# Four layers of graph attention on one chip: more heads turned by DMA in the third attention, and two homes for what the DMA reads

## The chip, the cores and the metric

The kernel runs on the eight cores of one Trainium2 chip. Each core computes one element of the batch, all with the same program, and no core speaks to another. The time is that of the slowest core, in microseconds of the device. The median of three runs of the kernel before is 553.21 us (550.93 to 554.54).

## The reference

Four layers follow one another on `x` (8 x 1024 x 256) with an adjacency matrix `adj` (8 x 1024 x 1024). Layers 0, 2 and 3 are attentions with 8 heads of 32; layer 1 is a graph attention with one head; layer 2 has a feed-forward block with a hidden width of 1024 behind its attention. The last attention, the one that the change touches most, is

```python
q = (x @ Wq.T + bq).reshape(b, n, H, DK).transpose(0, 2, 1, 3)      # k and v alike
logits = jnp.einsum('bhqd,bhkd->bhqk', q, k) / np.sqrt(DK)
logits = logits + jnp.log(jnp.clip(adj, ADJ_MIN, None))[:, None, :, :]
attn = jax.nn.softmax(logits, axis=-1)
out = jnp.einsum('bhqk,bhkd->bhqd', attn, v)
out = out.transpose(0, 2, 1, 3).reshape(b, n, d) @ Wo.T + bo
return _layer_norm(x + out, gamma, beta)
```

The first attention adds `log(adj + 1e-9)` to its logits and returns the attended values plus `x`.

## The kernel before

The program calls the three attentions 0, 1 and 2 (layers 0, 2 and 3). Each works through 64 units. A **unit** is one head for 128 queries against all 1024 keys, a 128 x 1024 tile in f32. Eight units are a **group** (two query tiles by four heads), so there are 8 groups, and two groups, even and odd, are a pair: heads 0 to 3 and heads 4 to 7 of the same two query tiles. In a group, `u % 4` is the head, so units 0 and 4 of a group hold its first head and units 1 and 5 its second.

Each engine has a loop over steps `s`, written out by hand; what an engine does in step `s` comes in a fixed order, and nothing overtakes. For unit `u`:

- TensorE makes the scores in two banks of PSUM (`scores`, line 954), one step ahead, when the unit two before has been read.
- VectorE adds the logarithm of the adjacency, finds the minimum and writes the tile to one of four slots of `probs`, or to a fifth home (`biased`, line 1441). Units that go by DMA have one more small VectorE operation, the lift (line 1446).
- ScalarE takes the exponential in place (line 1291).
- Three steps later (`LAG`) the tile is turned, keys onto partitions. On most units TensorE does it with eight transposes in two halves (`turn_probs`, line 963), through a ring of three PSUM banks. ScalarE copies the first half of each to `pt` (line 1255), VectorE the second (line 1498), save for the units with `u % 16 == 9` of attentions 1 and 2, of which ScalarE copies both (`turned_owner`).
- For the units that `by_dma` names, GpSimd splits the tile into a high and a low half in f16 instead (`split_unit`, lines 821 and 826), and SyncE issues a DMA transpose for each half into `pt` (`sp_turn_unit`, line 438). Both halves lie in one home per attention, `split_p`; GpSimd may write the next unit's high half when the DMA has read this unit's, and the low half likewise. Before, these are the units with `u % 4 == 0`, in attention 1 those of odd groups alone.
- From step 8 x group + 12 on TensorE multiplies the turned weights of a group with the values, in four blocks of two key tiles in steps 12, 14, 15 and 17 of that group's count (first-head units by three f16 products, line 970; the others in f32, line 1039). It waits ahead of the first block for all copies of the group and all of its DMA transposes.
- In attentions 1 and 2 a product with `Wo` follows each pair (line 1078), at `s` = 28, 44, 60 and at the end; VectorE adds it to `x` (line 1491).

SyncE's queue takes the transposes, and the loads of adjacency tiles behind them (`pair_done`), in one written order. In attention 2 a loaded tile is clipped by GpSimd (`clip`, line 784) at four places between splits; then ScalarE takes its logarithm.

## Time and profile before

| | |
|---|---|
| median of 3 runs | 553.21 us (550.93 to 554.54) |
| span of the profiled execution | 550.1 us on its slowest core; 545.1 to 550.1 on the eight |
| PE busy | 509.7 us, 93% of the span |
| DVE, ACT, POOL busy | 456.1 (83%), 427.9 (78%), 289.7 us (53%) |
| DMA engines | 46.4% of 16 engines' span for the queue that the kernel issues to |
| shares of the chain that ended last | PE 61%, DVE 17%, ACT 13%, issue 6%, DMA 2%, POOL 0% |

The span runs from the first to the last instruction of a core; no time of its own is given for the profiled execution beside it, so the run times are 0.8 to 4.4 us above this span. PE is TensorE, PEld its weight loads, DVE VectorE, ACT ScalarE, POOL GpSimd, SP SyncE; SPq is SyncE's DMA queue. A busy share says how full an engine is; the chain of waits says which of them the end depends on. In rows in order of time, the first number is the start from the beginning of the span, the second the duration; what stands in brackets is the idle time before it and who ended it.

### The profile page before, as it was taken

To read this page: it belongs to the slowest core of one execution; us is meant where nothing else is said; L and a number is where in the kernel's file an instruction comes from. 1 tells how busy PE (TensorE), PEld (TensorE's weight loads), DVE (VectorE), ACT (ScalarE), POOL (GpSimd) and SP (SyncE) were. 2 spreads that over 40 slices of the span, in tenths; PEclk is the share of its full clock that TensorE was granted. 3 is DMA by queue.
4 is the path that set the end of the run, shared out by engine and by line. 5 is a ranking of instruction groups with operands and counts; after the bars stand their busy time and mean duration, and the time that the engine had idled before them with its cause. 6 is when DMAs were issued, how large, how long until landed. Compare 5 with 4: busy or idle time off the path is not lost.

```text
span 550.1 us, 11738 instructions; the slowest of 8 cores (545.1 to 550.1 us)
## 1 busy us (share of the span) xinstructions
PE 509.7 (93%) x4410; PEld 344.5 (63%) x4410; DVE 456.1 (83%) x894; ACT 427.9 (78%) x740; POOL 289.7 (53%) x207
## 2 busy tenths in 40 slices
PE   7888999999998998889999999899998899999994
PEld 4455666666667874656666676546956566666663
DVE  3698999999759866999989999584249998999977
ACT  4478999998738846899999998586248999999970
POOL 5254458586842217987666706527214466664431
PEclk9998999999999999999999999999999999999998
DMA  7695776857626402715250613400028385843532
GB/s 202 163 204 123 221 165 93 199 97 186 86 87 203 140 32 91 177 39 114 40 117 10 96 52 73 138 3 1 1 77 192 77 155 79 152 77 60 77 59 76
DMA packets 102807, 58.25 MB, mean 106 GB/s; under 512 B 86720, under 2 KB 93632, under 8 KB 102624
## 3 DMA queue, kind: packets, MB, share of 16 engines
q1 hardware_dynamic: 102624, 57.45, 46.4%
q8 instruction: 35, 0.57, 0.4%
q14 instruction: 20, 0.16, 0.1%
q0 software_dynamic: 128, 0.07, 0.1%
HBM read 25.97 MB, written 1.05 MB: 49 GB/s over the span
## 4 chain that ended last, share of the span: by engine, by line
PE 61%; DVE 17%; ACT 13%; issue 6%; DMA 2%; SPq 0%; POOL 0%; DVEq 0%; POOLq 0%; ACTq 0%
PE bank_tr L963 19%; PE bank_sc L528 11%; PE bank_sc L954 9%; PE bank_o L1039 9%; DVE probs L1441 7%; ACT probs L1291 5%; PE bank_o L970 5%; ACT pt L1255 2%; PE bank_tr L1078 2%; PE bank_sc L1175 2%; DVE pt L631 2%; PE bank_sc L1172 1%; DVE pt L1498 1%; DMA k_cat<-pt 1%; DMA pt<-in_w_first 1%
## 5 line engine op out<-in xcount | busy, mean ns | idle before, releaser
L1291 ACT ACTIVATE probs<-probs,low_units 128x1024 f32<-128x1024 f32 x168 | 192.6, 1147 | 16.7 <-DVE low_units L1441 14.1
L1441 DVE CUSTOM_DVE_ANT_0 probs<-bank_sc,ring_adj 128x1024 f32<-128x1024 f32 x168 | 203.0, 1215 | 2.4 <-PE bank_sc L954 2.0
L963 PE MATMUL bank_tr<-ident,probs 128*128 128x128 f32 x1248 | 170.0, 277 | 13.3 <-ACT pt L1255 5.9
L963 PEld LDWEIGHTS bank_tr<-ident,probs 128*128 128x128 f32 x1248 | 140.7, 141 | 58.7 <-issue 20.9
L954 PE MATMUL bank_sc<-k_cat,q_cat 96*128 96x512 f16 (+1 forms) x384 | 112.5, 382 | 8.5 <-DVE low_units L1441 5.8
L1498 DVE COPY pt<-bank_tr 128x512 f32<-128x512 f32 x144 | 99.0, 687 | 20.9 <-PE bank_tr L963 18.6
L1255 ACT ACTIVATE pt<-bank_tr 128x512 f32<-128x512 f32 x168 | 97.8, 589 | 16.3 <-PE bank_tr L963 15.8
L1039 PE MATMUL bank_o<-pt,v_sb 128*32 128x256 f32 x1216 | 100.4, 384 | 0.0
L970 PE MATMUL bank_o<-pt,v_parts 128*32 128x256 f16 x480 | 65.0, 274 | 1.7 <-ACT pt L1255 1.7
L970 PEld LDWEIGHTS bank_o<-pt,v_parts 128*32 128x32 f16 x480 | 40.7, 96 | 31.9 <-issue 27.7
L954 PEld LDWEIGHTS bank_sc<-k_cat,q_cat 96*128 96x128 f16 (+1 forms) x384 | 34.5, 98 | 28.7 <-DVE low_units L1441 11.1
L1039 PEld LDWEIGHTS bank_o<-pt,v_sb 128*32 128x32 f32 x1216 | 39.3, 109 | 10.1 <-issue 6.1
L821 POOL TENSOR_SCALAR staged<-probs 128x1024 f16<-128x1024 f32 x12 | 12.5, 1045 | 49.8 <-ACT probs L1291 49.8
L572 ACT ACTIVATE pt<-bank_sc,vec 128x512 f16<-128x512 f32 x24 | 16.5, 688 | 22.0 <-PE bank_sc L528 22.0
L1291 ACT ACTIVATION_READ_ACCUMULATOR probs<-probs,low_units 128x1 f32 x168 | 32.2, 192 | 0.0
L841 POOL TENSOR_TENSOR small<-small,vec 128x4 f32<-128x4 f32 (+3 forms) x8 | 7.3, 909 | 44.4 <-DVE small L1569 44.4
L631 DVE TENSOR_TENSOR pt<-pt 128x512 f16<-128x512 f32 x24 | 19.7, 836 | 10.7 <-ACT pt L580 10.4
L858 POOL TENSOR_TENSOR x_sb<-x_sb,rows 128x512 f32<-128x512 f32 x12 | 15.6, 1319 | 21.1 <-PE bank_sc L514 16.4
L826 POOL TENSOR_TENSOR staged<-spare,staged 128x1024 f16<-128x1024 f32 x12 | 25.7, 2145 | 1.8
L826 POOL TENSOR_TENSOR staged<-probs,staged 128x1024 f16<-128x1024 f32 x12 | 25.7, 2142 | 1.6
L821 POOL TENSOR_SCALAR staged<-spare 128x1024 f16<-128x1024 f32 x12 | 12.6, 1046 | 26.2 <-ACT spare L1291 26.2
L579 ACT ACTIVATE pt<-bank_sc,vec 128x512 f16<-128x512 f32 x21 | 15.2, 725 | 14.3 <-PE bank_sc L528 9.0
(147 smaller groups left out, 808.0 us busy)
## 6 DMA issues: line engine op xcount, KB each, us to landing
ring_adj<-in_adj SPq DMA_DIRECT2D x32, 512.0 KB, 6.4
q_cat<-pt SPq DMA_DIRECT2D x30, 128.0 KB, 2.9
staged<-in_w_late SPq DMA_DIRECT2D x15, 256.0 KB, 4.8
k_cat<-pt SPq DMA_DIRECT2D x18, 128.0 KB, 2.3
k_cat<-pt SPq DMA_DIRECT2D x9, 256.0 KB, 4.0
x_sb<-in_x_rows SPq DMA_DIRECT2D x1, 1024.0 KB, 7.6
rows<-in_rows SPq DMA_DIRECT2D x1, 896.0 KB, 8.5
pt<-in_w_first SPq DMA_DIRECT2D x3, 256.0 KB, 6.5
```

The source lines that it names most:

```text
L528: last = pe.matmul(out, lhs(l, c), rhs(r, c), start=(k == 0), stop=(k == len(steps) - 1))
L631: dve.tensor_tensor(lo, whole, hi, ALU.subtract).then_inc(v_lo, 1)
L821: pool.tensor_scalar(hi, whole, 1.0, 0.0, ALU.mult, ALU.add).then_inc(p_hi, 1)
L826: pool.tensor_tensor(lo, whole, hi, ALU.subtract).then_inc(p_split, 1)
L954: last = pe.matmul(bank_sc[:, 2 * (u % 2) + h2, :], q_cat[0:rows, h, tile * P:(tile + 1) * P], k_cat[0:rows, h, h2 * HALF:(h2 + 1) * HALF] ...
L963: last = pe.transpose(bank_tr[:, turn.bank((*key, i)), q * P:(q + 1) * P], src[:, (4 * i + q) * P:(4 * i + q + 1) * P], ident[:, :])
L970: return pe.matmul(bank_o[0:HD, :], v_parts[:, v_part, m, group % 2, :], pt_parts[:, group % 2, :, p_part, m, :].rearrange("p (n j) q -> p ...
L1039: last = pe.matmul(bank_o[32 * j:32 * j + 32, :], v_sb[:, m, h * HD:(h + 1) * HD], pt[:, group % 2, :, m, :].rearrange("p (n j) q -> p n j ...
L1255: act.activation(dst, bank_tr[:, turn.bank(key), :], ACT.Copy).then_inc(turn_free["act"], 1)
L1291: act.activation(probs_slot(a, s), probs_slot(a, s), ACT.Exp, scale=-1.0, bias=lift_slot(s) if by_dma(a, s) else low_slot(s), accum_out=su ...
L1441: dve.tensor_tensor_reduce(probs_slot(a, u), bank_sc[:, 2 * (u % 2):2 * (u % 2) + 2, :], ring_adj[:, tile % 4, :], -1.0, BIG, ALU.add, ALU ...
L1498: dve.tensor_copy(dst, bank_tr[:, turn.bank(key), :].rearrange("p (m n) -> p m n", n=P)).then_inc(turn_free["dve"], 1)
```

## The change

`by_dma` takes a table of heads by attention and group: in attention 2's odd groups the units of the first two heads go by DMA, four a group and not two. That adds 8 units to the 40 that go by DMA: 9, 13, 25, 29, 41, 45, 57 and 61 of attention 2. The unit of which ScalarE copies both halves becomes `u % 16 == 10`, in attentions 1 and 2. Every attention has two homes for f16 halves, used in turn, so GpSimd waits for the DMA that read the unit before last. Four of attention 2's units write a sixth place of 128 x 1024 in the memory of `w_down`. The values' f16 halves of attention 2 hold two heads each. SyncE's loads of adjacency tiles come behind unit 13 of a pair, not 12. The clip is a minimum with 3.0e38 and a maximum with 1e-8 in one instruction, not a maximum alone.

```diff
@@ -97,23 +97,31 @@
...
+DMA_HEADS = ((1, 1), (0, 1), (1, 2))
+def dma_heads(a, group):
+    return DMA_HEADS[a][group % 2]
 def by_dma(a, u):
-    return u % 4 == 0 and (a != 1 or u // 8 % 2 == 1)
+    return u % 4 < dma_heads(a, u // 8)
...
-def dma_home(u):
-    return u // 4 % 2, u // 8 % 2
-def dma_count(a, u):
-    return 16 * sum(dma_home(v) == dma_home(u) for _, v in DMA_UNITS[:DMA_NTH[a, u]])
+def split_buffer(nth):
+    return (nth - 1) % 2
+def split_turned(nth):
+    return 16 * ((nth + 1) // 2)
@@ -126,7 +134,7 @@
...
-    return "act" if a and u % 16 == 9 else "dve"
+    return "act" if a and u % 16 == 10 else "dve"
@@ -335,11 +343,17 @@
...
     var_eps, rstd = small[:, 224:232], small[:, 232:240]
-    low_units = sb("low_units", [P, 8])
-    v_parts = sb("v_parts", [P, 2, NT, 2, HD], F16)
-    late_bytes = staged[:, 1:3, :].rearrange("p i n -> p (i n)")
-    split_p = [home.bitcast(F16).rearrange("p (s n) -> p s n", s=2)
-               for home in (w_o_both[:, :, :, :].rearrange("p a c n -> p (a c n)"), late_bytes, late_bytes)]
+    low_units = sb("low_units", [P, 12])
+    v_small = sb("v_parts", [P, 2, NT, 2, HD], F16)
+    v_parts = [v_small, v_small, w_down[:, 0].rearrange("p f n -> p (f n)").rearrange(
+        "p (s m g x) -> p s m g x", s=2, m=NT, g=2)]
+    late_bytes = staged[:, 1:3, :].rearrange("p i n -> p (i n)").bitcast(F16)
+    split_p = [[home.rearrange("p (s n) -> p s n", s=2) for home in pair] for pair in (
+        (w_o_both[:, :, :, :].rearrange("p a c n -> p (a c n)").bitcast(F16),
+         rows[:, 2:6, :].rearrange("p i n -> p (i n)").bitcast(F16)),
+        (late_bytes, w_qkv[0][:, 0:2].rearrange("p i s c n -> p (i s c n)")),
+        (late_bytes, w_up[:, 0].rearrange("p c n -> p (c n)")))]
+    more_probs = w_down[:, 1].rearrange("p f n -> p (f n)").bitcast(F32)
     pt_parts = flat.bitcast(F16).rearrange("p (b u s m q) -> p b u s m q", b=2, u=8, s=2, m=NT)
@@ -396,33 +410,38 @@
...
+    def slot_of(a, u):
+        return PROBS + u % 4 if u % 8 == 4 or (u % 8 == 5 and by_dma(a, u)) else u % PROBS
     def probs_slot(a, u):
-        if u % 8 == 4:
+        slot = slot_of(a, u)
+        if slot == PROBS:
             return qkv_bytes[:, 0:N] if a == 0 else spare[:, :]
-        return probs[:, u % PROBS, :]
-    def low_slot(u):
-        at = u % PROBS if u % 8 != 4 else PROBS
+        return more_probs if slot > PROBS else probs[:, slot, :]
+    def low_slot(a, u):
+        at = slot_of(a, u)
         return low_units[:, at:at + 1]
-    def lift_slot(u):
-        at = PROBS + 1 + u // 4 % 2
+    def lift_slot(a, u):
+        at = PROBS + 2 + 2 * (u // 4 % 2) + u % 4
         return low_units[:, at:at + 1]
-    def before_in_slot(u):
-        return u - (8 if u % 4 == 0 else 4)
+    def before_in_slot(a, u):
+        return max((v for v in range(u) if slot_of(a, v) == slot_of(a, u)), default=-1)
...
-        return u % 8 == (1 if by_dma(a, u // 8 * 8) else 0)
+        return u % 8 == dma_heads(a, u // 8)
...
-        group, (n, b) = u // 8, dma_home(u)
+        group, b, nth = u // 8, u // 8 % 2, DMA_NTH[a, u]
         if group >= 2:
@@ -434,8 +453,9 @@
...
         for part, split in enumerate((p_hi, p_split)):
-            sp.wait_ge(split, DMA_NTH[a, u])
-            sp.dma_start_transpose(pt_parts[:, b, u % 8, part], split_p[a][:, part]).then_inc(turned_in[part][n][b], 16)
+            sp.wait_ge(split, nth)
+            sp.dma_start_transpose(pt_parts[:, b, u % 8, part], split_p[a][split_buffer(nth)][:, part]
+                                   ).then_inc(turned_in[part][split_buffer(nth)], 16)
@@ -726,9 +746,10 @@
...
             sp_stack_rest(sp, 3)
-            for u in range(0, UNITS, 4):
-                sp_turn_unit(sp, 2, u)
-                if u % 16 == 12 and u < 32:
+            for u in range(UNITS):
+                if by_dma(2, u):
+                    sp_turn_unit(sp, 2, u)
+                if u % 16 == 13 and u < 32:
                     pair_done(2, u // 16)
@@ -781,7 +802,7 @@
...
                 pool.wait_ge(adj_in[i % 4], 16 * (i // 4 + 1))
-                pool.tensor_scalar(tile, tile, ADJ_MIN, None, ALU.max).then_inc(p_clip, 1)
+                pool.tensor_scalar(tile, tile, BIG, ADJ_MIN, ALU.min, ALU.max).then_inc(p_clip, 1)
@@ -811,27 +832,26 @@
...
-                nth, whole, (hi, lo) = DMA_NTH[a, u], probs_slot(a, u), (split_p[a][:, part] for part in range(2))
-                before = [v for b, v in DMA_UNITS[:nth - 1] if b == a][-1:]
+                nth, whole = DMA_NTH[a, u], probs_slot(a, u)
+                hi, lo = (split_p[a][split_buffer(nth)][:, part] for part in range(2))
                 pool.wait_ge(a_exp, exps_before[a] + u + 1)
-                for v in before:
-                    n, b = dma_home(v)
-                    pool.wait_ge(turned_in[0][n][b], dma_count(a, v))
-                    pool.wait_ge(p_split, nth - 1)
+                if nth > 2:
+                    pool.wait_ge(turned_in[0][split_buffer(nth)], split_turned(nth - 2))
+                    pool.wait_ge(p_split, nth - 2)
                 pool.tensor_scalar(hi, whole, 1.0, 0.0, ALU.mult, ALU.add).then_inc(p_hi, 1)
-                for v in before:
-                    n, b = dma_home(v)
-                    pool.wait_ge(turned_in[1][n][b], dma_count(a, v))
+                if nth > 2:
+                    pool.wait_ge(turned_in[1][split_buffer(nth)], split_turned(nth - 2))
                 pool.wait_ge(p_hi, nth)
...
-                heads = v_sb[:, :, :].rearrange("p m (g x) -> p m g x", g=2)[:, :, :, 0:HD]
+                heads = v_sb[:, :, :].rearrange("p m (g x) -> p m g x", g=2)[:, :, :, 0:HD * max(DMA_HEADS[a])]
+                hi, lo = (v_parts[a][:, part] for part in range(2))
                 pool.wait_ge(turn_free["dve"], turn.nth[turn.index[(a, "V", V_PIECES - 1)]])
-                pool.tensor_scalar(v_parts[:, 0], heads, 1.0, 0.0, ALU.mult, ALU.add).then_inc(p_v, 1)
+                pool.tensor_scalar(hi, heads, 1.0, 0.0, ALU.mult, ALU.add).then_inc(p_v, 1)
                 pool.wait_ge(p_v, 2 * a + 1)
-                pool.tensor_tensor(v_parts[:, 1], heads, v_parts[:, 0], ALU.subtract).then_inc(p_v, 1)
+                pool.tensor_tensor(lo, heads, hi, ALU.subtract).then_inc(p_v, 1)
@@ -921,12 +941,14 @@
...
                 add_row(pair, R_BO[2])
-            for n in range(2 * GROUPS):
-                split_unit(2, 4 * n)
-                if n == 0:
+            CLIP_BEHIND = {16: 4, 20: 5, 32: 6, 36: 7}
+            for u in range(UNITS):
+                if by_dma(2, u):
+                    split_unit(2, u)
+                if u == 0:
                     split_v(2)
-                if n in (4, 5, 8, 9):
-                    clip(3 * NT + 4 + (4, 5, 8, 9).index(n))
+                if u in CLIP_BEHIND:
+                    clip(3 * NT + CLIP_BEHIND[u])
             reciprocal_std(5, 0, 4)
@@ -964,11 +986,11 @@
...
-            def weigh_parts(group, m, term):
+            def weigh_parts(a, group, j, m, term):
                 v_part, p_part = TERMS[term]
-                return pe.matmul(bank_o[0:HD, :], v_parts[:, v_part, m, group % 2, :],
-                                 pt_parts[:, group % 2, :, p_part, m, :].rearrange("p (n j) q -> p n j q", n=2)[:, :, 0, :],
+                return pe.matmul(bank_o[HD * j:HD * j + HD, :], v_parts[a][:, v_part, m, group % 2, HD * j:HD * j + HD],
+                                 pt_parts[:, group % 2, :, p_part, m, :].rearrange("p (n j) q -> p n j q", n=2)[:, :, j, :],
                                  start=(m == 0 and term == 0), stop=(m == NT - 1 and term == 2), skip_group_check=True)
@@ -1021,28 +1043,27 @@
...
                                 pe.wait_ge(turn_free[owner], turned_by(a, group, owner))
-                            if by_dma(a, 8 * group):
-                                for v in (8 * group, 8 * group + 4):
-                                    n, b = dma_home(v)
-                                    for part in range(2):
-                                        pe.wait_ge(turned_in[part][n][b], dma_count(a, v))
+                            of_group = [DMA_NTH[a, v] for v in range(8 * group, 8 * group + 8) if by_dma(a, v)]
+                            for nth in of_group[-2:]:
+                                for part in range(2):
+                                    pe.wait_ge(turned_in[part][split_buffer(nth)], split_turned(nth))
                             if group == 0:
...
                         for m in tiles:
-                            if by_dma(a, 8 * group):
-                                weigh_parts(group, m, 0)
-                            for j in range(by_dma(a, 8 * group), HG):
+                            for j in range(dma_heads(a, group)):
+                                weigh_parts(a, group, j, m, 0)
+                            for j in range(dma_heads(a, group), HG):
                                 h = HG * g + j
...
                                     start=(m == 0), stop=(m == NT - 1), skip_group_check=True)
-                            if by_dma(a, 8 * group):
-                                weigh_parts(group, m, 1)
-                                last = weigh_parts(group, m, 2)
+                            for term in (1, 2):
+                                for j in range(dma_heads(a, group)):
+                                    last = weigh_parts(a, group, j, m, term)
                         if NT - 1 in tiles:
@@ -1439,11 +1460,11 @@
...
                 dve.tensor_tensor_reduce(probs_slot(a, u), bank_sc[:, 2 * (u % 2):2 * (u % 2) + 2, :],
-                                         ring_adj[:, tile % 4, :], -1.0, BIG, ALU.add, ALU.min, low_slot(u)
+                                         ring_adj[:, tile % 4, :], -1.0, BIG, ALU.add, ALU.min, low_slot(a, u)
                                          ).then_inc(v_low, 1)
...
                     dve.wait_ge(v_low, v_low_before[a] + u + 1)
-                    dve.tensor_scalar(lift_slot(u), low_slot(u), LIFT, None, ALU.add).then_inc(v_lift, 1)
+                    dve.tensor_scalar(lift_slot(a, u), low_slot(a, u), LIFT, None, ALU.add).then_inc(v_lift, 1)
```

## Rows read from the trace of the kernel before

**Rows 1.** Busy time by engine in four stretches: length, busy (instructions), clock, DMA share, GB/s

```profile
418.00:448.11 30.11, 26.50 (x223) 17.48 (x221) 28.62 (x55) 28.84 (x52) 16.80 (x12) 1.00 0.62 112
448.11:462.15 14.04, 13.86 (x140) 8.96 (x138) 13.68 (x27) 13.74 (x26) 11.91 (x7) 1.00 0.70 133
462.15:477.86 15.71, 15.52 (x148) 10.59 (x146) 13.96 (x28) 14.44 (x27) 6.55 (x5) 1.00 0.58 128
491.88:507.57 15.69, 15.51 (x147) 10.59 (x146) 14.86 (x32) 14.42 (x27) 6.54 (x5) 1.00 0.36 70
```

**Rows 2.** Chain of waits of the whole span: start us, us on the chain, what

```profile
436.13 0.81 ACT pt L1255 x2
...
465.41 1.84 PE bank_tr L1078 x8
...
469.86 0.21 PE bank_o L970
...
470.86 0.54 PE bank_sc L954 x2
...
472.39 1.02 PE bank_tr L963 x8
...
476.16 1.04 PE bank_tr L963 x8
...
477.86 1.18 DVE probs L1441
...
479.11 0.60 PE bank_sc L954 x2
```

**Rows 3.** Groups of instructions, 462.15 to 491.88: count, busy us, mean ns, idle before

```profile
L963 PE MATMUL bank_tr<-ident,probs 128*128 128x128 f32 x96 | 12.8, 276 | 0.0
```

**Rows 4.** VectorE in order of time: start us, us, instruction, idle before it

```profile
464.77 0.08 DVE L1441 DVE_READ_ACCUMULATOR2_ANT low_units<- 128x1 f32 x1
464.89 0.15 DVE L1446 TENSOR_SCALAR low_units<-low_units 128x1 f32<-128x1 f32 x1
...
467.36 0.69 DVE L1491 TENSOR_TENSOR x_sb<-x_sb,bank_tr 128x512 f32<-128x512 f32 x1 [1.09 <-PE bank_tr L1078]
...
491.27 0.69 DVE L1498 COPY pt<-bank_tr 128x512 f32<-128x512 f32 x1
```

**Rows 5.** ScalarE in order of time

```profile
464.56 1.06 ACT L1255 ACTIVATE pt<-bank_tr 128x512 f32<-128x512 f32 x2
...
467.72 0.60 ACT L1255 ACTIVATE pt<-bank_tr 128x512 f32<-128x512 f32 x1 [0.70 <-PE bank_tr L963]
...
476.78 0.60 ACT L1255 ACTIVATE pt<-bank_tr 128x512 f32<-128x512 f32 x1 [0.19 <-PE bank_tr L963]
```

**Rows 6.** GpSimd in order of time

```profile
449.52 2.76 POOL L784 TENSOR_SCALAR ring_adj<-ring_adj 128x1024 f32<-128x1024 f32 x1 [0.69 <-DMA ring_adj<-in_adj]
...
526.27 1.04 POOL L821 TENSOR_SCALAR staged<-spare 128x1024 f16<-128x1024 f32 x1 [4.29 <-ACT spare L1291]
527.47 2.14 POOL L826 TENSOR_TENSOR staged<-spare,staged 128x1024 f16<-128x1024 f32 x1
```

**Rows 7.** The DMA transposes (line 438), 410 to 545 us

```profile
DMA to landing us min/median/max: 3.0/3.1/5.5
```

**Rows 8.** GpSimd tensor_scalar forms of the whole span, by shape

```profile
L784 POOL TENSOR_SCALAR ring_adj<-ring_adj 128x1024 f32<-128x1024 f32 x8 | 22.4, 2806 | 1.1 <-DMA ring_adj<-in_adj 0.7
...
L803 POOL TENSOR_SCALAR ring_adj<-ring_adj 128x1024 f32<-128x1024 f32 x8 | 8.4, 1052 | 0.6
```

**Rows 9.** TensorE weigh block with four f32 heads, second attention, in order of time

```profile
247.79 1.07 PE L1039 MATMUL bank_o<-pt,v_sb 128*32 128x256 f32 x16
```

**Rows 10.** Tail: ScalarE's exponential of unit 61, TensorE's last group

```profile
527.65 1.14 ACT L1291 ACTIVATE probs<-probs,low_units 128x1024 f32<-128x1024 f32 x1
...
536.52 0.27 PE L970 MATMUL bank_o<-pt,v_parts 128*32 128x256 f16 x1 [0.83 <-ACT pt L1255]
```

**Rows 11.** Who waited for whom on GpSimd, 65 to 138 us (first attention)

```profile
POOL w_o_both L821 <- DMA pt<-w_o_both: 12.2, 4, 7.8
```

6 lines of the change are left out of this document (3 added, 3 removed).

## The prediction

> **What bounds the kernel now.** I read the page first: three engines are near full and the chain is mostly TensorE's. The change acts almost only in the third attention, so I took the busy times of that attention in stretches that begin at like places [rows 1]. A pair of groups repeats every 29.7 us: one stretch of 14.04 us, one of 15.71. In the short one TensorE (13.86), VectorE (13.68) and ScalarE (13.74) are equally full. The long one holds the two units that leave TensorE, the product with `Wo` (1.84 us on the chain [rows 2]) and TensorE busy for 15.52, with VectorE at 13.96 (14.86 where row statistics fall in it) and ScalarE at 14.44. The long stretch is TensorE's, so the added heads stand in the right half. The first pair (30.11 us) is another matter: TensorE is busy for 26.50 only, ScalarE for 28.84.
>
> Next the chain of waits [rows 2], to see which transposes are on it. TensorE leads from the `Wo` product (465.41) to the transposes of unit 31 (476.16 to 477.20). Unit 29's (472.39, 1.02 us) are in it, unit 25's are not: at the head of a stretch the chain goes from TensorE through VectorE's copy and its biased sum (477.86, 1.18 us) back to scores at 479.11, and the transposes of unit 25 (33 in the stretch shown) lie beside that detour of 1.9 us.
>
> **The parts.** *TensorE, transposes.* Eight units fewer, at 12.8/12 = 1.07 us each [rows 3], is 8.5 us of work, but only what is on the chain counts. Per odd group the first unit's (25, 41, 57) is worth 0, since the detour through VectorE stays: cover is there, and were it gone the work would be gone too. The second unit's is worth at most 1.02 us. Then VectorE and ScalarE must follow. VectorE loses two copies (25's were ScalarE's; it loses 29's and 26's, which goes to ScalarE) and has 1.09 us of idle before its `Wo` sum [rows 4]; it follows. ScalarE loses two copies of unit 25 ahead of the `Wo` product, 1.06 us for both [rows 5], where it then idles 0.70 us for TensorE, so nothing comes of it. Behind that it gains a copy (26) and loses one (29), and from 467.72 to 476.78 it works with 0.19 us idle at the end: ScalarE is late next. I take 0.7 us for the second unit, between 0.2 (ScalarE stays as it is) and 1.02.
>
> *The first odd group.* There the chain is ScalarE's, with unit 9's two copies on it for 0.81 us [rows 2]. They go: 0.8 us, and unit 13 gives 0.7 as above.
>
> *The tail.* Units 57 and 61. Before, TensorE begins the last group's block at 536.52, after an idle 0.83 us for a copy [rows 10]. Without unit 61's transposes it could come some 1.4 us sooner. But now the block waits for the DMA of unit 61. GpSimd starts unit 60 at 526.27 and is done with it at 529.6 (1.04 and 2.14 us and the gaps, 3.34 us a unit [rows 6]); unit 61's exponential starts at 527.65 [rows 10] and is done by 528.9, so it waits for GpSimd; its low half is done at 533.0, and a transpose lands 3.1 us after issue, 3.0 to 5.5 [rows 7]: 536.1. Since unit 60 is itself about 0.5 earlier and unit 61 about 0.5 later (the copy of 58), I take a start at 536.0, a gain of 0.5, between 1.4 (the DMA free) and -2.0 (5.5 us to land).
>
> *Lifts.* Eight more small VectorE operations; one is 0.15 us and moves the next sum from 464.77 to 465.04, 0.27 us against 0.08 for the read-out alone [rows 4]. For the second units it lies before the idle 1.09 us, free. For units 25, 41 and 57 it lies in the short stretch, where VectorE's copy (491.27) follows TensorE by 0.03 us and the next sum follows the copy; there I charge 0.27 each, 0.8 in all. For unit 9 ScalarE is the slower one: 0.
>
> *Weighing.* Two heads take three f16 products each and two take f32. A block of two key tiles takes 1.00 us on the chain with one f16 head (469.86 to 470.86 [rows 2]) and 1.07 with none, modelled ends included [rows 9]. Columns of different heads work beside each other, so two f16 heads cost 0; if they did not overlap, six products of 0.107 us (half of the 0.21 between f32 passes) would add 0.64 us to each of 16 blocks, 10 us. Issue alone (20 products and not 18 in 1.00 us) gives 0.11 a block, 1.8 us in all. I take 0, by the nearer row, and keep 1.8 for the range.
>
> *GpSimd, SyncE, DMA.* Eight more splits at 3.34 us are 26.7 us on an engine that is idle for 9 of 15.7 us in the long stretch [rows 1]. In one steady pair: unit 24 from 459.5, 25 to 466.2, 28 from its exponential at 466.8 to 470.1, 29 to about 473.4. Its transpose lands by 476.5 and the block that reads it starts, shifted, at about 478.8: 2.3 us of slack, which covers the splits. Sixteen more DMA transposes fit: DMA engines are busy for 0.36 to 0.70 [rows 1]. SyncE's adjacency loads come behind unit 13's low half, some 2 us later than now; GpSimd's clip already waited 0.69 us for that load [rows 6] and will hold unit 20's split about 3 us, which has until the third group's block, some 4 us after its landing. The values' split doubles (about 1.8 us more at the start, before unit 4's). Cost of all: 0 while that slack stands.
>
> *Two homes.* In the first attention GpSimd waited 12.2 us for transposes that read the one home, four times [rows 11]. These go. Nobody waited for GpSimd there (0% of the chain), so it is worth 0; a gain would need TensorE to wait for a DMA ahead of a block, and no row has that. In the third attention the second home is what allows units 8 and 9 back to back.
>
> *The owner's move* in the second attention shifts one copy by a unit, from ahead of an idle to behind it: 0, between -0.2 and 0.2 in each of its four pairs.
>
> *Clip.* GpSimd's maximum alone takes 2.81 us on this tile, two operators (multiply, add) 1.05 [rows 8]. Minimum and maximum in one has no row: bounds are 1.05 and 5.6 (each operator at the single one's price). I take 1.05, as the form with two immediates is the nearest. It is off the chain: 0. The Trainium skill ("GPSIMD Engine Reference", "Elementwise — side-by-side cycle accounting") gives a best loop of about 1.8 cycles an element, an estimate of 1.5 us for this tile; the trace has both less and more, and the sum is the same by it.
>
> **The sum.** First odd group 0.8 + 0.7; two steady ones 2 x 0.7; tail 0.5; lifts -0.8: a gain of 2.6 us. The profiled span of 550.1 would be 547.5. The median before stands 3.1 above that span, so I forecast 553.2 - 2.6 = 550.6 us. Its own range: 549.2 (1.02 for each of three second units, 0.4 more in the tail) to 553 (0.2 each, weighing 0.11 in part of the blocks).
>
> **The rivals.** *TensorE's whole saving comes through* (chance 0.13): VectorE gets ahead during the `Wo` product and the detour shrinks. The 1.09 us idle speaks for it, the fixed order against it. All 8.5 us less 0.8 for lifts: 545.5.
>
> *Nothing moves* (0.19): ScalarE sets the pace in each odd group (0.2 us each) and the DMA of unit 61 gives back the tail. The full ScalarE in [rows 5] speaks for it. 0.8 + 0.8 - 0.8 - 0.5 = 0.3: 552.9.
>
> *The clip is slow* (0.07): were it 5.6 us, six splits (20.0) and two clips (11.2) in a pair are 31.2 us against 29.7. GpSimd becomes the bound: with the late load, unit 29's half is done about 5 us later than above, and TensorE waits about 3 us ahead of the block, in the two pairs that have clips. 6 less 2.6 is a loss of 3.4: 556.6. It decides from about 3.5 us a clip. That the maximum alone is slower than two operators shows that GpSimd has slow forms; that both operators are immediates speaks against it. By the Trainium skill, same page and section, data-dependent branching costs about 12 cycles an element; a clip that branched would then take 10 us, an estimate, and the loss would be larger.
>
> *The DMA is late* (0.10): with sixteen more transposes in the queue, those beside adjacency loads take 5.5 us and more [rows 7], the block ahead of which TensorE waits loses 1 to 3 us in four groups, 2.6 is eaten and more: 556, and 559 or more in a third of this case.
>
> *The two f16 heads don't overlap* (0.04): 10 - 2.6 gives 560.6.
>
> **How the numbers follow.** The likeliest case has 0.47. The range takes it in with "nothing moves", reaches half of the whole saving's case below and half of the slower ones above (some 0.18 stays out), and holds the bounds of weighing (1.8) and of the tail (2.0): 546.0 to 555.0. A measurement of this kernel tells about 1%, 5.5 us, from no change. Faster by more than 1% (below 547.7): the whole saving, and 0.05 of the likeliest case where more comes through than I see, 0.18. Slower by more than 1% (above 558.7): non-overlap and a third of the late DMA and part of the slow clip, 0.08. Within 1%: 0.74.
>
> **What would show it.** In the profile after: the third attention's long stretch near 15.0 us with TensorE busy about 13.4 in it and the short one near 14.3; VectorE and ScalarE named in the chain where unit 29's transposes stood; weigh blocks of 1.0 us; clips of 1.05 us; in the tail a wait for a DMA ahead of the last group's first block; no GpSimd wait for a DMA in the first attention. It is wrong if TensorE waits for transposes in the steady pairs, if the long stretch falls below 14.5 us or stays above 15.5, or if the first two attentions change their length by more than 0.5 us.

## The result, and the profile after

The changed kernel takes **550.32 us** (median of 13 runs), the kernel before beside it on the same chip 551.38 (13 runs): a ratio of **0.9959, with a 95% interval of 0.9940 to 0.9979**, a gain of 2.3 us (1.2 to 3.3) where 2.6 were forecast. Some runs of either kernel fall into a slower state at a lower clock (three of 13 here, one before); the medians count them, the ratio and the gain do not. Its profiled execution has a span of 546.1 us, against 550.1 before. That the number fits does not mean that its terms do. Several are off, and a loss that no term spoke of ate what they had left out.

The page of the changed kernel. Line numbers are some 21 higher than in the rows of before: 963 is 985 (transposes), 970 and 1039 are 992 and 1060 (weighing in f16 and f32), 954 is 976 (scores), 1255 and 1498 are 1276 and 1519 (the copies), 1291 is 1312 (exponential), 1441 is 1462 (biased sum), 821 and 826 are 841 and 845 (GpSimd's splits).

```profile
span 546.1 us, 11716 instructions; the slowest of 8 cores (541.7 to 546.1 us)
...
PE 503.8 (92%) x4378; PEld 339.4 (62%) x4378; DVE 450.5 (82%) x894; ACT 423.5 (78%) x732; POOL 301.8 (55%) x223
...
PE 60%; DVE 18%; ACT 10%; issue 7%; DMA 3%; SPq 1%; POOL 0%; DVEq 0%; POOLq 0%; ACTq 0%
...
L992 PE MATMUL bank_o<-pt,w_down 128*32 128x256 f16 x288 | 27.7, 287 | 2.0 <-DMA pt<-w_up 2.0
```

The last row is new. It holds all 288 f16 products of the third attention (192 before, 96 for the second heads), whose value halves now lie in `w_down`, and on this core TensorE waits there once, 2.0 us, for a DMA transpose. The next view gives busy times by engine in stretches that begin at the biased sums of units 0, 19, 27, 35, 43 and 51 of the third attention, on core 1, with the columns of [rows 1]. The first begins 0.2 us early. The first of [rows 1] begins 3 us behind the sum of unit 0 (418.00 against 415.03), so these two are not to be compared; the later ones are cut at like places:

```profile
411.83:443.73 31.90, 27.62 (x231) 18.19 (x230) 30.45 (x61) 29.37 (x52) 23.33 (x16) 1.00 0.79 145
443.73:457.99 14.26, 13.72 (x148) 8.90 (x145) 13.75 (x28) 14.24 (x27) 9.73 (x7) 1.00 0.94 171
457.99:472.63 14.64, 13.58 (x132) 8.86 (x131) 12.83 (x26) 12.86 (x25) 12.15 (x9) 1.00 0.83 152
472.63:486.68 14.05, 13.86 (x148) 8.83 (x145) 13.72 (x28) 14.03 (x27) 9.05 (x7) 1.00 0.66 142
486.68:501.33 14.65, 13.59 (x132) 8.86 (x131) 13.63 (x31) 12.88 (x25) 11.80 (x9) 1.00 0.98 132
```

The long stretch went from 15.67 to 14.65 us, by 1.02 us, all of a unit's transposes, where 0.7 us was forecast; no engine is full in it any more (TensorE 13.6, VectorE 12.8, ScalarE 12.9). The short one stayed at 14.05. GpSimd's work in the long one nearly doubled, from 6.55 to 12.15 us, and nothing waited for it.

**What one core doesn't show.** I measured the same distances on all eight cores. "First" is from the biased sum of unit 0 to that of unit 19, "short" 19 to 27, "long" 27 to 35, "tail" from the biased sum of unit 63 to the start of VectorE's last row.

| us | before, all cores | after, six cores or three | after, the other cores |
|---|---|---|---|
| second attention, units 0 to 19 | 34.48 | 33.99 | 33.99 |
| first | 33.07 | 31.69 (six) | 33.26, 33.32 |
| short behind it | 14.05 | 14.24 to 14.29 (six) | 14.03 |
| long | 15.67 | 14.65 | 14.65 |
| units 51 to 63 | 22.43 | 22.22 | 22.22 |
| tail | 16.53 | 16.26 to 16.39 (three) | 17.79 to 17.87 (five) |
| whole third attention | 131.47 | 127.75 to 130.79 over the eight | |

Before, the eight cores agreed within 0.03 us. Now they are 3.0 us apart, and the kernel's time is that of the slowest. TensorE in order of time shows why, at its first f16 product of the last group, on core 7 and then on core 0:

```profile
528.05 0.29 PE L992 MATMUL bank_o<-pt,w_down 128*32 128x256 f16 x2 [1.95 <-DMA pt<-w_up]
...
530.82 0.29 PE L992 MATMUL bank_o<-pt,w_down 128*32 128x256 f16 x2 [1.97 <-DMA pt<-w_up]
```

and the busy times of the 6 us behind, core 7 and core 0 (TensorE's clock is the third column from the end):

```profile
528.16:534.16 6.00, 5.44 (x88) 3.87 (x86) 4.06 (x11) 0.39 (x1) 0.76 (x1) 1.00 0.01 3
...
530.92:536.92 6.00, 5.63 (x82) 3.43 (x80) 2.45 (x7) 0.38 (x1) 0.75 (x1) 0.72 0.01 3
```

The same wait, 1.95 and 1.97 us. Behind it core 7 keeps a granted clock of 1.00, which is 2.4 GHz, and has a tail of 16.28 us. Core 0's clock falls to a mean of 0.72, that is part of the 6 us at 1.2 GHz, and its tail is 17.87: **1.6 us lost to the clock after a wait for a DMA**. The Trainium skill ("TensorE: Matmul & The Clock Gate", "What's actually happening") has these two levels, the lower one for an engine that has stood idle; the trace agrees as to the levels.

The first group has the same pattern. TensorE in order of time there, core 0 and then core 1, and below it the busy times of four us, again core 0 and core 1:

```profile
431.66 0.60 PE L976 MATMUL bank_sc<-k_cat,q_cat 96*128 96x512 f16 x2 [1.20 <-DVE low_units L1462]
...
432.09 0.60 PE L976 MATMUL bank_sc<-k_cat,q_cat 96*128 96x512 f16 x2 [1.20 <-DVE low_units L1462]
```

```profile
432.00:436.00 4.00, 4.00 (x31) 2.86 (x30) 2.19 (x6) 2.91 (x6) 3.70 (x4) 0.57 0.69 132
...
432.00:436.00 4.00, 3.91 (x40) 2.84 (x41) 3.22 (x9) 3.84 (x8) 3.85 (x3) 1.00 0.71 137
```

With a unit of transposes less ahead of them, both cores wait 1.20 us for VectorE; one goes on at 1.00, the other at 0.57, and takes 33.32 us for the stretch instead of 31.69. At the same place of the kernel before, the wait was 0.33 us (core 1), and all eight cores kept 1.00:

```profile
434.91 0.60 PE L954 MATMUL bank_sc<-k_cat,q_cat 96*128 96x512 f16 x2 [0.33 <-DVE low_units L1441]
```

### The profile page after: what moved, and what is told of

Read it like the earlier page. It is cut to its first block, busy times and chain, and to the rows that moved or that the text cites. A ratio compares the mean times of both kernels' runs of the same rounds, so it can differ in the third digit from the quotient of the medians.

```text
span 546.1 us, 11716 instructions; the slowest of 8 cores (541.7 to 546.1 us)
## 1 busy us (share of the span) xinstructions
PE 503.8 (92%) x4378; PEld 339.4 (62%) x4378; DVE 450.5 (82%) x894; ACT 423.5 (78%) x732; POOL 301.8 (55%) x223
## 4 chain that ended last, share of the span: by engine, by line
PE 60%; DVE 18%; ACT 10%; issue 7%; DMA 3%; SPq 1%; POOL 0%; DVEq 0%; POOLq 0%; ACTq 0%
PE bank_tr L985 19%; PE bank_sc L548 10%; PE bank_sc L976 9%; PE bank_o L1060 9%; DVE probs L1462 8%; PE bank_o L992 5%; ACT probs L1312 4%; PE bank_sc L1196 2%; DVE pt L1519 2%; PE bank_tr L1099 2%; PE bank_sc L1193 2%; DMA pt<-in_rows 2%; DVE pt L651 2%; ACT pt L1276 1%; DMA ring_adj<-in_adj 1%
## 5 line engine op out<-in xcount | busy, mean ns | idle before, releaser
L1462 DVE CUSTOM_DVE_ANT_0 probs<-bank_sc,ring_adj 128x1024 f32<-128x1024 f32 x164 | 198.2, 1216 | 7.4 <-PE bank_sc L976 7.2
L985 PE MATMUL bank_tr<-ident,probs 128*128 128x128 f32 x1184 | 162.1, 278 | 12.1 <-ACT pt L1276 5.1
L985 PEld LDWEIGHTS bank_tr<-ident,probs 128*128 128x128 f32 x1184 | 134.5, 142 | 54.9 <-issue 19.2
L1276 ACT ACTIVATE pt<-bank_tr 128x512 f32<-128x512 f32 x160 | 93.6, 591 | 18.1 <-PE bank_tr L985 17.5
L1519 DVE COPY pt<-bank_tr 128x512 f32<-128x512 f32 x136 | 93.4, 687 | 15.7 <-PE bank_tr L985 14.9
L992 PE MATMUL bank_o<-pt,v_parts 128*32 128x256 f16 x288 | 38.9, 274 | 0.8 <-ACT pt L1276 0.8
L992 PEld LDWEIGHTS bank_o<-pt,v_parts 128*32 128x32 f16 x288 | 24.4, 96 | 18.7 <-issue 16.4
L592 ACT ACTIVATE pt<-bank_sc,vec 128x512 f16<-128x512 f32 x24 | 16.5, 686 | 19.9 <-PE bank_sc L548 19.9
L992 PE MATMUL bank_o<-pt,w_down 128*32 128x256 f16 x288 | 27.7, 287 | 2.0 <-DMA pt<-w_up 2.0
L831 POOL TENSOR_TENSOR ring_adj<-ring_adj,col_row 128x1024 f32<-128x1024 f32 x8 | 19.0, 2374 | 16.2 <-ACT col_row L1268 16.0
L841 POOL TENSOR_SCALAR w_o_both<-probs 128x1024 f16<-128x1024 f32 x8 | 8.4, 1047 | 33.1 <-ACT probs L1312 33.1
```

Source lines behind the costliest of these rows:

```text
L841: pool.tensor_scalar(hi, whole, 1.0, 0.0, ALU.mult, ALU.add).then_inc(p_hi, 1)
L985: last = pe.transpose(bank_tr[:, turn.bank((*key, i)), q * P:(q + 1) * P], src[:, (4 * i + q) * P:(4 * i + q + 1) * P], ident[:, :])
L992: return pe.matmul(bank_o[HD * j:HD * j + HD, :], v_parts[a][:, v_part, m, group % 2, HD * j:HD * j + HD], pt_parts[:, group % 2, :, p_par ...
L1276: act.activation(dst, bank_tr[:, turn.bank(key), :], ACT.Copy).then_inc(turn_free["act"], 1)
L1462: dve.tensor_tensor_reduce(probs_slot(a, u), bank_sc[:, 2 * (u % 2):2 * (u % 2) + 2, :], ring_adj[:, tile % 4, :], -1.0, BIG, ALU.add, ALU ...
L1519: dve.tensor_copy(dst, bank_tr[:, turn.bank(key), :].rearrange("p (m n) -> p m n", n=P)).then_inc(turn_free["dve"], 1)
```

## The experiments

Ten runs were made. Ratios are to the kernel before on the same chip.

**The owner's move alone.** The second attention was 0.5 us shorter, at the edge of what the prediction allowed. Kernel before, with

```
-    return "act" if a and u % 16 == 9 else "dve"
+    return "act" if a and u % 16 == (10 if a == 1 else 9) else "dve"
```

> The kernel before with one edit: in the second attention the unit of which ScalarE copies both halves is u % 16 == 10 and not 9. Theory A (ScalarE is the bound in the first 19 steps of that attention, and unit 9's second copy lies in its chain ahead of unit 12's exponential, while unit 10's lies behind an idle): the stretch from the first biased sum of the second attention to the twentieth goes from 34.48 us to 33.99, as it did in the changed kernel; nothing else moves; the time falls by 0.5 us. Rival B (those 0.5 us came from the second home, GpSimd no longer blocked): the stretch stays at 34.48. Forecast on record: between -0.2 and 0.2 a pair.

Ratio 0.9979 (0.9958 to 1.0001). Units 0 to 19 of the second attention take 34.00 us on every core, as in the changed kernel, and nothing else moved (33.08, 14.04, 15.67, 16.53). So the 0.5 us is this one copy's. TensorE in order of time, kernel before (core 1):

```profile
244.47 1.06 PE L963 MATMUL bank_tr<-ident,probs 128*128 128x128 f32 x8 [0.38 <-ACT pt L1255]
246.36 1.06 PE L963 MATMUL bank_tr<-ident,probs 128*128 128x128 f32 x8 [0.39 <-ACT o_turned L1274]
```

and the same place in this kernel (core 0), where the second row's wait is gone:

```profile
243.40 1.06 PE L963 MATMUL bank_tr<-ident,probs 128*128 128x128 f32 x8 [0.39 <-ACT pt L1255]
...
244.80 1.06 PE L963 MATMUL bank_tr<-ident,probs 128*128 128x128 f32 x8
```

Before, ScalarE did two copies (at 243.74) ahead of the next exponential and of `o_turned`, for which TensorE waited 0.39 us. Now only one copy stands there, and `o_turned` comes 0.47 us sooner. It happens once, in the first pair, where ScalarE is the late one, not in each of the four.

**Two homes and the clip alone.** Changed kernel, with one head by DMA and the owner as before:

```
-DMA_HEADS = ((1, 1), (0, 1), (1, 2))
+DMA_HEADS = ((1, 1), (0, 1), (1, 1))
-    return "act" if a and u % 16 == 10 else "dve"
+    return "act" if a and u % 16 == 9 else "dve"
```

and the third attention's values split as in the other two.

> The changed kernel without its added heads and without the move of the owner: two homes, the clip as minimum and maximum, the new semaphores and nothing else. Theory A (nobody waits for GpSimd): the waits of GpSimd for the transposes of the first attention are gone, clips take 1.04 us and not 2.8, and every stretch of the three attentions is as before (34.48, 33.07, 14.04 and 15.67 us); time within 0.3 us of before. Rival B: the second home carries part of the gain, the first attention becomes shorter by 0.3 us or more.

Ratio 0.9997 (0.9976 to 1.0019); every stretch as before (34.47, 33.07, 14.04, 15.67, 16.53). GpSimd's waits for a DMA in the first attention are gone and its clips take 1.04 us, and neither is worth anything here: GpSimd was not on the chain.

**Two heads with one home.** Changed kernel, with

```
 def split_buffer(nth):
-    return (nth - 1) % 2
+    return 0
 def split_turned(nth):
-    return 16 * ((nth + 1) // 2)
+    return 16 * nth
...
-                if nth > 2:
-                    pool.wait_ge(turned_in[0][split_buffer(nth)], split_turned(nth - 2))
-                    pool.wait_ge(p_split, nth - 2)
+                if nth > 1:
+                    pool.wait_ge(turned_in[0][split_buffer(nth)], split_turned(nth - 1))
+                    pool.wait_ge(p_split, nth - 1)
```

(the wait for the second half likewise).

> The changed kernel with one home for each attention: GpSimd waits for the DMA of the unit just before. Theory A (with four units in an odd group GpSimd needs the second home): each of the added units waits for a transpose of about 3.1 us behind its neighbour's high half, some 2 us more a unit, so unit 29's low half is done 4 to 6 us later than with two homes; it had 2 to 3 us of slack, so TensorE waits 2 to 4 us ahead of the block that reads it in each of three odd groups and more in the tail: slower than the changed kernel by 6 to 14 us. Rival B (the slack covers it): the odd stretches stay at 14.65 us and only the tail grows, by 2 us.

Ratio 1.0497 (1.0459 to 1.0535), 580.56 us: the direction is theory A's, the size two to five times what I gave it. The chain of waits (start, us on the chain, what), core 1:

```profile
437.95 3.22 DMA pt<-staged
441.18 0.07 issue
441.25 2.15 POOL staged L845
443.40 0.02 issue
443.42 3.18 DMA pt<-staged
446.60 0.07 issue
446.67 2.15 POOL staged L845
448.82 0.02 issue
448.84 3.06 DMA pt<-staged
451.90 0.24 issue
452.14 0.40 PE bank_o L992 x2
```

Each split stands behind the landing of the one before it, each landing behind its split: 5.4 us a unit, three in a row, ahead of TensorE. And TensorE pays twice. The short stretch of this core:

```profile
446.11:466.66 20.55, 16.22 (x148) 10.73 (x145) 14.00 (x28) 14.67 (x26) 13.28 (x9) 0.83 0.75 132
```

Of the 6.5 us by which it is longer than 14.05, TensorE idles for 4.3 (20.55 less 16.22), and the same 148 matmuls that take 13.86 us at clock 1.00 take 16.22 at a mean of 0.83: the clock adds 2.4.

The long stretches stay at 14.65 us; the short ones take 20.0 to 24.0, units 51 to 63 take 28.3 to 30.4, the tail 23.4 to 24.9. So the second home is worth nothing with one head and some 30 us with two. It is what makes the change possible.

**One head in the last odd group.** Changed kernel, with

```
-    return DMA_HEADS[a][group % 2]
+    return 1 if (a, group) == (2, 7) else DMA_HEADS[a][group % 2]
```

> The changed kernel with one head by DMA in the last group (units 57 and 61 are turned by TensorE again). Theory A (the tail is set by the DMA of unit 61: TensorE idles 2.0 us for it, and on half of the cores its clock falls to 0.72 or 0.86 behind that idle): no wait for a DMA in the tail, granted clock 1.00 there, and from the last biased sum to the end 16.5 us on all cores where the changed kernel has 16.3 to 18.3; but the stretch ahead of it loses the second unit's saving, so against the changed kernel the cores at full clock gain 0 to 0.5 us and the others 1 to 1.8; the time, which is that of the slowest core, falls by 1 us. Rival B (the clock falls without the idle too): the spread of the tails stays and the time is the same.

Ratio 0.9924 (0.9899 to 0.9950). The tail is 16.53 us on all eight cores; theory A holds. Without unit 61's DMA to wait for, no core's clock falls there. The first stretch is still 31.69 us on five cores and 33.26 to 33.31 on three, and on four of the five the short stretch behind it now takes 14.5 to 15.4. The program is the changed kernel's up to that point, so this is not the edit's doing. On three of the four (cores 2, 4 and 5) TensorE waits 0.64 to 1.27 us for the DMA transposes of the first odd group; on core 0, which waits 1.49 us, the profile names a copy of ScalarE instead. Cores 0, 1, 4 and 5 wait 0.54 to 0.83 us more for the transposes of group 5, and their units 51 to 63 take 22.6 to 22.9 us. The longest wait that is put down to a DMA at each place (core 2, then core 1):

```profile
447.60 0.29 PE L992 MATMUL bank_o<-pt,w_down 128*32 128x256 f16 x2 [1.27 <-DMA pt<-w_up]
...
504.54 0.29 PE L992 MATMUL bank_o<-pt,w_down 128*32 128x256 f16 x2 [0.83 <-DMA pt<-w_up]
```

**One head in the first odd group, and in both.** Two more kernels make the square complete: one head in groups 1 and 7,

```
+    return 1 if (a, group) in ((2, 1), (2, 7)) else DMA_HEADS[a][group % 2]
```

> The kernel after the change, with one head, not two, by DMA in the first and in the last odd group of the third attention; two heads in groups 3 and 5 alone. Theory A: where one head remains the stretches are those of the kernel before: 33.07 us for the first 19 units on all cores, 16.53 us from the last subtraction to the end, with TensorE's granted clock at 1.00 ahead of them; the steady long stretches stay 14.65 us, 2 x 1.02 us below. No core differs from another by over 1 us in the third attention. Time 0.5 (owner's move) + 2.0 us below the kernel before: ratio 0.995 to 0.996, and 1.0 to 1.4 us above the run with one head in the last group alone on the cores where TensorE kept its clock, level with it on the others. Rival B: the first odd group gives nothing anyway, as it is given back in the next even group (one core of the run before had 31.69 and then 15.39 us): then this kernel is level with the one that has one head in the last group alone, ratio 0.992 to 0.994.

and one head in group 1 alone:

```
+    return 1 if (a, group) == (2, 1) else DMA_HEADS[a][group % 2]
```

> The fourth of the four combinations: one head, not two, by DMA in the first odd group of the third attention; two in groups 3, 5 and 7. Theory A: the loss of the last group is its own (TensorE's 2 us of waiting for the DMA of unit 61 and, on some cores, a lower clock behind it), so from the last subtraction to the end it is 16.3 to 18.6 us, longer than 16.53 on most cores; the first stretch is 33.07 us and the next 14.05 on all cores. The third attention takes 128.9 to 131.3 us, its slowest cores no earlier than the changed kernel's: ratio 0.995 to 0.998. Rival B: the last group's loss needs the idle wait of the first group before it (the clock gate remembers it): then the tail is 16.3 to 16.6 us on all cores and the ratio is 0.992 to 0.994.

| groups with two heads | first | tail | third attention, least to most of the cores | ratio (95%) |
|---|---|---|---|---|
| 1, 3, 5, 7 (the change) | 31.69 or 33.3 | 16.3 to 17.9 | 127.8 to 130.8 | 0.9959 (0.9940 to 0.9979) |
| 1, 3, 5 | 31.69 or 33.3 | 16.53 | 128.1 to 130.1 | 0.9924 (0.9899 to 0.9950) |
| 3, 5, 7 | 33.07 | 16.3 to 18.1 | 129.0 to 130.8 | 0.9954 (0.9927 to 0.9981) |
| 3, 5 | 33.07 | 16.53 | 129.2 to 129.3 | 0.9922 (0.9897 to 0.9947) |

The last group's second head costs the slowest core 0.7 to 1.5 us of third attention (130.8 against 130.1 and 129.3) and 0.3% of the time. The first group's changes the ratio by nothing that shows (0.9959 beside 0.9954, 0.9924 beside 0.9922), though each of these intervals is some 1.4 us wide to either side. For the kernel with 3 and 5 the stretches came as theory A has them and the ratio as rival B has it, level with one head in the last group alone. For the kernel with 3, 5 and 7, theory A: the tail's loss does not need the wait in the first group.

A gain that most cores have and the ratio does not show is one of a maximum. On the cores that keep their clock the first group gains 1.38 us and gives 0.2 back in the next stretch; on the others it costs 0.2; in each execution seen with two heads there, two to five of the eight cores were of the others, and the slowest core sets the time.

**The held VectorE instruction.** In the tail a 128x4 instruction of VectorE took 1.88 us, and began and ended beside GpSimd's last split (VectorE, then GpSimd, changed kernel, core 0):

```profile
525.66 1.88 DVE L1590 TENSOR_SCALAR small<-small 128x4 f32<-128x4 f32 x1
...
525.35 2.16 POOL L845 TENSOR_TENSOR w_up<-w_down,w_up 128x1024 f16<-128x1024 f32 x1
```

The Trainium skill ("SBUF — State Buffer", "SBUF: two separate sides") has an exclusive lock on the ports that GpSimd shares with VectorE's instructions in a two-port mode, under which the later of the two stands until the other's instruction is over; the ends, 527.54 and 527.51, agree. I moved it three units later:

```
-                    if a and s == HALF_FREE - 4:
+                    if a and s == HALF_FREE - (4 if a == 1 else 1):
```

> The kernel after the change, with one instruction of VectorE in the third attention moved: the variance of the first heads is added to its column three units later, behind the splits of unit 61. In the changed kernel this 128x4 instruction takes 1.88 us (core 0) where it took 0.17 before, and it ends where GpSimd's second split of unit 61 ends. Theory A: VectorE is held by GpSimd there, but that is not what ends the tail: TensorE waits 2 us for the DMA of unit 61, which GpSimd's splits set. So the instruction takes about 0.2 us again, TensorE's wait for the DMA stays within 0.3 us of 2.0, and from the last subtraction to the last VectorE instruction it stays 16.3 to 18.3 us; time within 0.5 us of the changed kernel's. Rival B: the held VectorE is the loss of the tail: that stretch falls to 15 to 16.5 us on every core, time 1.0 to 1.8 us below the changed kernel's.

It took 0.16 us (527.86, core 0), and that was all: TensorE waited 1.94 to 2.60 us for the DMA, and the ratio is 0.9966 (0.9943 to 0.9989). The tail was 17.8 to 18.6 us on seven cores and 16.3 on one. Cores 2 and 3 (3 is the one with 16.3) came some 14 us late into the third attention in this execution; the six others all have 17.8 to 18.6. Theory A: the held instruction costs nothing here.

**Two heads in the even groups too.** With one head in the last group,

```
-DMA_HEADS = ((1, 1), (0, 1), (1, 2))
+DMA_HEADS = ((1, 1), (0, 1), (2, 2))
```

> Two heads by DMA in the even groups of the third attention too, one in the last group. TensorE loses another 3 to 4 blocks of transposes of about 1 us, and GpSimd gets two more splits of 3.3 us (clip 1.05, copy 1.05 and subtraction 2.15 are its instructions) in each pair of groups. Theory A: GpSimd becomes the bound: 8 units x 3.2 us of splits and its clips and cuts of about 2 x 1.1 us are 28 us or more against a pair of 28.7 us, with waits between; TensorE waits for transposes by DMA again, steady pairs take 29 to 32 us, time 1 to 8 us above the changed kernel's, GpSimd over 25 us busy per pair. Rival B: what one more block off TensorE gave in odd groups (1.02 us each) it gives here too: short stretches 13.0 us, not 14.03, time 2 to 4 us below the changed kernel's. Rival C: the short stretch is bound by ScalarE (14.03 of 14.05 us busy) and stays at 14.0, time level.

Ratio 1.0177 (1.0136 to 1.0218), 562.86 us, 12 us above the changed kernel: theory A's sign, beyond its size. But rival B's gain is there as well. Core 1, a short stretch and the long one behind it:

```profile
451.56:464.68 13.12, 12.03 (x132) 7.17 (x130) 12.88 (x28) 12.42 (x24) 9.56 (x8) 1.00 1.04 181
464.68:485.39 20.71, 15.20 (x140) 9.74 (x138) 13.01 (x27) 13.24 (x25) 17.16 (x12) 0.84 0.74 140
```

The short stretch fell by 0.93 us to 13.12 on all cores, so it was not ScalarE's (rival C fell). The long one rose to between 19 and 22.4. GpSimd is busy for 26.7 us of this pair's 33.8, not full, so my "GpSimd becomes the bound" is too simple. The chain of waits at its end and after it (same core):

```profile
483.39 1.05 POOL staged L841
...
484.51 6.90 DMA pt<-staged
...
491.49 2.12 POOL w_up L845
...
494.77 2.15 POOL staged L845
```

Splits and transposes go round one after the other, and one transpose here is 6.9 us on the chain; TensorE waited 4.45 us at 471.01 for a DMA and ran at a mean of 0.84 of the clock. The number of homes, GpSimd and the queue bound it together; which of them first was not taken apart.

**The change once more.** Unchanged, beside the three kernels above (one head in 1 and 7, the moved instruction, the even groups):

> The kernel after the change, unchanged, on the chip that the other kernels of this call run on, so that its time and its spread from core to core are seen twice. Theory A: TensorE's clock is at 0.6 to 0.7 behind the idle waits of the first odd group and of the last on some cores and not on others, and which cores these are is not fixed: the stretches are 31.7 or 33.3 us and 16.3 to 18.3 us again, on other cores. Rival B: it is a trait of the cores: cores 0 and 3 alone are long in the first stretch again, cores 0, 2, 3, 4 and 5 in the last. Ratio to the kernel before 0.994 to 0.998 in both.

Ratio 0.9959 (0.9938 to 0.9979), theory A: first stretches of 31.7 us now on cores 1, 2 and 7 and of 33.2 to 33.3 on the rest, tails of 16.3 to 16.9 on 2, 3 and 7, of 17.8 to 17.9 on 0, 1, 4 and 5. Core 6 waited 2.69 us, ran the 6 us around the end of that wait at 0.51 and took 19.99. So it is not a trait of a core.

The profiled executions with two heads in the last group and two homes (four) have 32 tails. TensorE waited 1.9 to 2.7 us for the DMA in all; 23 show a clock of 0.73 or less behind it. The seven executions with one head in that group (the kernel before among them) have 56 tails, all of 16.52 to 16.54 us. The length of the wait does not decide: one core waited 2.52 us and kept 1.00.

**The better version.** Groups 3 and 5 alone, once more, in more rounds:

> The kernel with two heads in groups 3 and 5 alone once more, in five rounds, as the version that may beat both kernels. Theory A: its ratio to the kernel before is 0.9922 again, within 0.990 to 0.995: 2 x 1.02 us for the two second units, 0.5 us for the owner's move in the second attention, the rest from the spread of the cores; third attention 129.2 us on all cores. Rival B: its gain over the changed kernel (0.9959) was chance, ratio 0.995 to 0.997.

Ratio 0.9934 (0.9909 to 0.9959), 547.81 us; third attention 129.2 to 129.3 us on all cores: theory A, though the interval alone reaches into rival B's range. On each of the two chips its runs are about 1.4 us below those of a kernel with two heads in the last group (means 548.4 and 549.8; 548.0 and 549.3); taken together that is 1.4 us, give or take 0.8, an estimate from the spread of these runs. It is the best of what ran, level with the kernel that keeps two heads in group 1.

## Why the prediction was right, and where it was not

**The second unit's transposes: right mechanism, undersized.** The forecast took 0.7 us of at most 1.02 because "ScalarE is late next". It was 1.02 each time. In [rows 5] ScalarE looked pressed with 0.19 us of idle, but at the head of that stretch it stood 0.70 us waiting for TensorE; with TensorE sooner it moved up, and busy for 12.86 of 14.64 us it has slack now. 0.64 us too little over two steady groups. The first unit's transposes are worth 0 there, as said: only one unit's time is gone. In the kernel with two heads in the even groups the short stretches lose 0.93 us, again about one unit's transposes of two.

**Lifts: wrong.** 0.27 us in each short stretch were charged, 0.8 in all. The short stretch between groups 3 and 5 is 14.05 us before and after, and VectorE is busy for 13.68 and 13.72 us in a short one. Where group 1 keeps one head, the stretch with unit 25's lift is 14.05 us too. They cost 0; the gap between two sums in [rows 4] was no cost of the stretch. What covers it I did not isolate.

**The first odd group: nearly right at full clock, lost without it.** 1.5 us forecast, 1.38 less 0.2 found on the cores that keep their clock, and a loss of 0.2 on the others. The forecast also had no wait for a DMA here; its slack was worked out for a steady pair alone. There is next to none in this group: of the changed kernel's cores at full clock, two wait 0.20 and 0.35 us for the transposes, and in the execution with one head in the last group it was up to 1.27. The 0.2 us itself comes also on cores with no such wait (14.24 us); ScalarE is busy for 14.24 of 14.26 us there, and its cause was not isolated.

**The tail: right in its times, wrong in what follows.** GpSimd's last half is done at 527.51, 2.99 us after the biased sum of unit 63 (forecast, in the same measure: 533.0, 3.0 after it), the landing 3.3 us behind that. The block starts 6.30 us after the sum, 6.54 before; with the 0.21 us from units 51 to 63 that is 0.45 sooner, 0.5 forecast. The step missing is the next: a wait of 2 us at TensorE is itself dear, since its clock may fall behind it. In place of +0.45 the slowest cores have -1.1. The change of form in [rows 10], from a wait of 0.83 us for a copy to one of 2 us for a DMA, should have been priced with what follows it at half the clock.

**Owner's move: wrong.** Charged at 0 within 0.2 for each pair, it is 0.5 us in the first pair of the second attention and 0 in the other three. Its step, "from ahead of an idle to behind it", looked at the idle and not at the `o_turned` behind the copies for which TensorE waited. The 0.2 us between units 51 and 63 comes on 49 of 56 cores of the kernels with two homes and the owner moved in the third attention (the one with two heads in even groups aside) and on none without, with one head or two in group 7. It may be the owner's too. But the same kernels all have two heads in group 5, whose blocks fall into that stretch, and no run tells the two apart.

**Weighing, clip, homes: right; GpSimd and the DMA: right in the steady groups of the changed kernel's profile.** A block with two f16 heads takes 0.99 us on the chain (core 1, 474.52 to the transposes at 475.51), 0 extra:

```profile
474.52 0.22 PE bank_o L992 x2
...
474.84 0.11 PE bank_o L992 x3
...
475.06 0.11 PE bank_o L992 x3
...
475.28 0.23 PE bank_o L1060 x2
475.51 0.37 PE bank_tr L1086 x2
```

GpSimd in order of time (unit 29's low half, and the next clip after it), and TensorE's block that reads that half:

```profile
467.00 2.16 POOL L845 TENSOR_TENSOR w_up<-w_down,w_up 128x1024 f16<-128x1024 f32 x1
...
475.12 1.04 POOL L805 TENSOR_SCALAR ring_adj<-ring_adj 128x1024 f32<-128x1024 f32 x1 [1.17 <-DMA ring_adj<-in_adj]
...
474.45 0.29 PE L992 MATMUL bank_o<-pt,w_down 128*32 128x256 f16 x2
```

Done at 469.16, 11.2 us into the stretch (11.25 forecast); landed by about 472.4, with a median of 3.2; the block starts without a wait at 474.45: 2.1 us of slack, 2.3 forecast. The clip takes 1.04 us, the nearer of its bounds. That disposes of the slow clip and of heads that don't overlap. The late DMA is not quite disposed of: in the steady groups no core of the changed kernel's first profile waited, but in the execution with one head in the last group four cores waited 0.54 to 0.83 us for group 5's transposes, and in two others one core each 0.34 and 0.41. This is what the forecast had named as a sign of being wrong. "Sixteen more DMA transposes fit" held only just: the DMA share of the long stretch rose from 0.58 to 0.83, of the next long one from 0.36 to 0.98. "Nothing moves" and "the whole saving" fell to the long stretch of 14.65 us.

**The sum.** At full clock it is 1.2 (first group) + 2.04 (steady ones) + 0.45 (tail) + 0.5 (owner) = 4.2 us, and cores 1 and 7 show it: 131.47 - 127.9 and 0.49, 4.1. On the slowest core 0.7 + 0.5 = 1.2 remain. The measured gain of 2.3 us lies between; as I read it, the slowest core of a run is not always the one with both losses (the stages ahead of the third attention differ by some us between cores as well). So the number was right by luck in part: 2.6 was met by missing 1.6 us of gain (4.2 less 2.6) and 1.9 of loss (4.2 less 2.3), which nearly cancel.

## What to carry to other kernels

Work moved off a full engine onto a transfer pays only where the transfer lands ahead of its reader on every core: find the groups with slack (here 2.1 us in groups 3 and 5, and in one execution even that was used up) and leave out those without (a last group with nothing behind it). In this kernel a wait of 2 us on TensorE cost its own length and, behind 23 of 32 such waits, 1.6 us or so more in clock; on eight cores that do the same, price such a wait as if it always fell so, because the slowest counts. The second home was worth nothing by itself and everything to the change that needed it: test such a buffer with and without.

## What the hardware showed that I had not expected

- The same idle of TensorE (1.94 to 1.98 us) left a granted clock of 1.00 on some cores and of 0.72 over the next 6 us on others, in one execution and with the places changed in the next; 1.20 us in the first group did likewise (1.00 or 0.57 over 4 us). Where those waits were gone, no core fell. What chooses between the two is open.
- GpSimd's maximum and minimum in one instruction take 1.04 us on 128x1024 f32, where the maximum alone took 2.81 [rows 8]: the form with two operators is the faster.
- A VectorE tensor_scalar on 128x4 elements took 1.88 us beside a GpSimd tensor_tensor and 0.16 away from it.
- The same transposes land in time in one execution and late in another. Behind the first odd group TensorE waited up to 0.35 us for them in the changed kernel and up to 1.27 us in the kernel with one head in the last group, which is the same program up to there. Why they were later was not taken apart; the DMA share of that short stretch was 0.87 to 1.13 on the five cores, and 0.71 to 0.94 on the six of the changed kernel.
